# Prologue rows on two engines, later value products, an earlier transpose of the output, and a final sum on TensorE

## The edit

Rows of the prologue: GpSimd no longer normalises; two tiles of each batch go to VectorE and two to ScalarE, and the statistics are cut into more portions. Attention: the product of key block 3 moves to the first exponential item of the second step after, the others to the last three exponential items of the next step, and `turn_back` stands ahead of `max_rows`. Each product now counts in `s_pv`, and an exponential waits for the last product that reads its buffer. Final stage: the two routed rows of a token lie side by side in DRAM, three pairs are loaded ahead, and TensorE adds them and the shared row by products with the identity into PSUM, where VectorE and ScalarE read the sum.

```diff
 RING = 3
-ITEMS = (("max", 0), ("exp", 0), ("max", 1), ("exp", 1), ("max_rows", 0), ("turn_back", 0),
+ITEMS = (("max", 0), ("exp", 0), ("max", 1), ("exp", 1), ("turn_back", 0), ("max_rows", 0),
          ("max", 2), ("exp", 2), ("max", 3), ("exp", 3), ("max", 4), ("exp", 4))
...
+PRODUCTS = {("exp", 0): (2, 3), ("exp", 2): (1, 0), ("exp", 3): (1, 1), ("exp", 4): (1, 2)}
+LAST_READ = (0, 3, 0, 3, 2)
 EARLY = 2
...
         idx_cur = sb("idx_cur", [P, 2, 2, NT], I32)
-        picked = area(0, 4).rearrange("p (a k t c) -> p a k t c", a=2, k=2, c=C)
-        summed = area(4, 3).rearrange("p (a t c) -> p a t c", a=3, c=C)
+        picked = area(0, 6).rearrange("p (a t k c) -> p a t k c", a=3, k=2, c=C)
         final = area(7, 2).rearrange("p (a t c) -> p a t c", a=2, c=C)
...
         PAIRS = B // 2
+        def summed(n, t):
+            return ps[:, 2 * (n % 4) + t // NT, t % NT * C:(t % NT + 1) * C]
         def pair_of(t, n):
...
             return t[:, 4 * b:4 * b + 4, :] if isinstance(b, int) else t[:, bass.ds(4 * b, 4), :]
+        GROUPS = tuple(last for _, last in X_LOADS)
+        def rows_of_batch_ready(engine, b):
+            engine.wait_ge(s_root1, ROOT1_OPS * (1 + sum(b >= last for last in GROUPS)))
+            if b >= 2:
+                engine.wait_ge(s_xT, b - 1)
         y_flat = y_sb[:].rearrange("p t c -> p (t c)")
...
             sp.wait_ge(s_st, 5 * QUADS)
-            sp.wait_ge(s_pv, QUADS)
+            sp.wait_ge(s_pv, NT * QUADS)
             for e in range(E):
...
             def pick(n):
-                for k in range(2):
-                    at = (k * TILES + R * n) * P
-                    sp.dma_start(picked[:, n % 2, k], ys_dram[at:at + R * P].rearrange("(t p) c -> p t c", p=P)).then_inc(s_pick[n % 2], 16)
-            for n in range(2):
+                for h in range(2):
+                    at = 2 * (R * n + NT * h) * P
+                    sp.dma_start(picked[:, n % 3, NT * h:NT * h + NT].rearrange("p t k c -> p t (k c)"),
+                                 ys_dram[at:at + 2 * NT * P].rearrange("(t p k) c -> p t (k c)", p=P, k=2)).then_inc(s_pick[n % 3], 16)
+            for n in range(3):
                 pick(n)
             for n in range(PAIRS + 2):
-                if n + 2 < PAIRS:
-                    sp.wait_ge(s_comb, n + 1)
-                    pick(n + 2)
+                if n + 3 < PAIRS:
+                    sp.wait_ge(s_sum, n + 1)
+                    pick(n + 3)
                 if n >= 2:
...
             pool.iota(tag_i[:, 0:BLANKS], pattern=[[P, BLANKS]], base=2 * TILES * P, channel_multiplier=1)
-            pool.iota(tag_i[:, BLANKS:BLANKS + 2 * TILES], pattern=[[TILES * P, 2], [P, TILES]], base=0, channel_multiplier=1)
+            pool.iota(tag_i[:, BLANKS:BLANKS + 2 * TILES], pattern=[[1, 2], [2 * P, TILES]], base=0, channel_multiplier=2)
             chain(pool.iota(tag_i[:, BLANKS + 2 * TILES:], pattern=[[ROOM, E]], base=0, channel_multiplier=0))
...
             pool.tensor_copy(ident_bf[:], ident[:]).then_inc(s_const, 1)
-            groups = (2, 4, 8, 16)
-            def normal_rows(b):
-                pool.wait_ge(s_root1, ROOT_OPS * (1 + sum(b >= last for last in groups)))
-                if b >= 2:
-                    pool.wait_ge(s_xT, b - 1)
-                for t in range(NT):
-                    at = NT * b + t
-                    last = pool.tensor_scalar(xn[:, b % 2, t, :], x_sb[:, at, :], mv1[:, at, 0:1], rstd1[:, at:at + 1],
-                                              ALU.subtract, ALU.mult)
-                last.then_inc(s_xn, 1)
-            for b in range(4):
-                normal_rows(b)
             chain(pool.memset(blank, 0.0))
             pool.tensor_copy(blank[:, :, PLACE], tag_i[:, 0:BLANKS].rearrange("p (r o) -> p r o", o=1)).then_inc(s_zset, 1)
-            for b in range(4, B):
-                normal_rows(b)
             def mask(blocks, count):
...
                     return
-                ge(pool, s_pv, g - 2)
+                ge(pool, s_pv, NT * (g - 2))
                 q = (gs + 1) % 4
...
             expert_steps(pool, expert_tile)
-            for n in range(PAIRS + 1):
-                if n < PAIRS:
-                    par = n % 2
-                    pool.wait_ge(s_pick[par], 32 * (n // 2 + 1))
-                    pool.tensor_tensor(picked[:, par, 0], picked[:, par, 0], picked[:, par, 1], ALU.add).then_inc(s_sum, 1)
-                if n >= 1:
-                    ring = (n - 1) % 3
-                    pool.wait_ge(s_seedC, SEED_OPS * n)
-                    newton(pool, s_passed, s_newtC, NEWTON_OPS * (n - 1), rstd3[:, ring, :], root3[:, ring, 0, :], root3[:, ring, 2, :])
+            for n in range(PAIRS):
+                ring = n % 3
+                pool.wait_ge(s_seedC, SEED_OPS * (n + 1))
+                newton(pool, s_passed, s_newtC, NEWTON_OPS * n, rstd3[:, ring, :], root3[:, ring, 0, :], root3[:, ring, 2, :])
         @block.scalar
...
                     act.activation(part[:, b, s, 1, :], rest[:, b, s, :], ACT.Copy).then_inc(s_first[b][1], 1)
+            def normal_rows(b):
+                rows_of_batch_ready(act, b)
+                for t in range(NT // 2, NT):
+                    at = NT * b + t
+                    last = act.activation(xn[:, b % 2, t, :], x_sb[:, at, :], ACT.Identity, scale=rstd1[:, at:at + 1],
+                                          bias=shift1[:, at:at + 1])
+                last.then_inc(s_xn[1], 1)
+            normal_rows(0)
+            normal_rows(1)
             keep_xT(0)
             first_parts(0)
+            normal_rows(2)
             keep_xT(1)
             second_parts(0)
             keep_v(0)
             first_parts(1)
+            normal_rows(3)
             keep_xT(2)
             second_parts(1)
             keep_v(1)
             for b in range(3, B):
+                if b + 1 < B:
+                    normal_rows(b + 1)
                 keep_xT(b)
...
                             act.wait_ge(s_zero, 16)
-                        if n == 0:
-                            ge(act, s_pv, g - 1)
+                        if gs >= 2:
+                            act.wait_ge(s_pv, NT * (g - 2) + LAST_READ[n] + 1)
                         bank = pair_at(gs, "exp", n)
                         act.activation(pT[:, gs % 2, n, :], ps[:, bank:bank + 2, :].rearrange("p a b -> p (a b)"),
                                        ACT.Exp).then_inc(s_exp, 1)
                     if n == 0 and 0 <= gs - 2 < QUADS:
-                        act.wait_ge(s_pv, g - 1)
+                        act.wait_ge(s_pv, NT * (g - 1))
                         ge(act, s_tb, g - 3)
...
                 for t in range(R):
-                    last = act.activation(final[:, par, t, :], summed[:, n % 3, t, :], ACT.Identity,
+                    last = act.activation(final[:, par, t, :], summed(n, t), ACT.Identity,
                                           scale=rstd3[:, n % 3, t:t + 1], bias=shift[:, n % 3, t:t + 1])
...
             def turn_xn(b):
-                pe.wait_ge(s_xn, b + 1)
+                pe.wait_ge(s_xn[0], b + 1)
+                pe.wait_ge(s_xn[1], b + 1)
                 ge(pe, s_xT_sb, b - 1)
...
             def products(gs, g, kb):
-                buf, slot = (gs - 1) % 2, (gs - 1) % 4
+                buf, slot = gs % 2, gs % 4
                 bank = PV_BANKS[buf]
                 if kb == 0:
-                    pe.wait_ge(s_vcur, g)
-                    ge(pe, s_outT, g - 2)
+                    pe.wait_ge(s_vcur, g + 1)
+                    ge(pe, s_outT, g - 1)
                 if kb < 3:
-                    pe.wait_ge(s_masked, UNITS * g - 2 + kb)
+                    pe.wait_ge(s_masked, UNITS * g + 3 + kb)
                 for i in range(4):
                     rg, head = divmod(i, 2)
                     n, at = ((2 * head, 0), (2 * head + 1, 0), (4, 256 * head), (2 * head + 1, 384))[kb]
                     w = T - kb * P
                     last = pe.matmul(ps[32 * i:32 * i + 32, bank, kb * P:T], v_cur[:, slot, kb, i, :],
                                      pT[:, buf, n, 512 * rg + at:512 * rg + at + w], start=(kb == 0), stop=(kb == 3))
-                if kb == 3:
-                    last.then_inc(s_pv, 1)
+                last.then_inc(s_pv, 1)
             def step(gs, g):
...
                             turn_back(gs, g, bank)
-                    if kind == "exp" and n < 4 and 0 <= gs - 1 < QUADS:
-                        products(gs, g, n)
+                    if (kind, n) in PRODUCTS:
+                        late, kb = PRODUCTS[kind, n]
+                        if 0 <= gs - late < QUADS:
+                            products(gs - late, g - late, kb)
             quad_steps(pe, step)
...
             expert_steps(pe, expert_tile)
+            for n in range(PAIRS):
+                pe.wait_ge(s_pick[n % 3], 32 * (n // 3 + 1))
+                ge(pe, s_normal, n - 3)
+                for h in range(2):
```

(58 more changed lines are left out.)

## The program it belongs to

```python
# x: (16, 512, 128) fp32
x = x + layernorm(attention(layernorm(x)))
x = x + layernorm(ffn(layernorm(x)))

def attention(x):                      # 16 heads of 8, causal
    q, k, v = (x @ w_lat @ w_heads for each of q, k, v)     # latent width 32
    att = softmax(where(causal, q @ k.T / sqrt(8), -inf))
    return (att @ v) @ w_proj + b_proj

def ffn(x):                            # a shared GEGLU expert (256) and the top 2 of 12 experts (384)
    ys = geglu(x @ Ws1 + bs1) @ Ws2 + bs2
    w = softmax of the two largest of (x @ Wr + br) / 1.5
    return ys + sum over both e of w[e] * (geglu(x @ We1[e] + be1[e]) @ We2[e] + be2[e])
```

## Baseline

| | before |
|---|---|
| measured | 1329.92 us (1328.99 to 1334.1) |
| profiled execution | 1331.33 us, span 1329.6 us |
| busy share of the span | PE 81%, DVE 63%, ACT 59%, POOL 56% |

### Its profile

How to read it: one execution, slowest core, us unless ns; L and a number is a source line. 1 busy time by engine, 2 the same in 40 slices (tenths; PEclk the granted TensorE clock), 3 DMA queues, 4 the chain that set the end, 5 groups by cost and what they waited for, 6 DMA issues and landing times.

```text
span 1329.6 us, 31301 instructions
## 1 busy us (share of the span) xinstructions
PE 1074.7 (81%) x8260; PEld 609.2 (46%) x8260; DVE 834.0 (63%) x2078; ACT 780.5 (59%) x1334; POOL 740.0 (56%) x1480
## 2 busy tenths in 40 slices
PE   4569888988888898988877888855999999999400
PEld 2533232333232233332235556434888888888300
DVE  7457677777676767777738888522454454445396
ACT  2436666676666666666654676523666666666234
POOL 7935555555556555555420577773555555555485
PEclk9779999999999999999986999997999999999755
DMA  7802333233333332232134344442222222222373
GB/s 209 163 21 79 92 86 90 70 96 83 86 84 84 87 89 80 81 96 74 38 103 145 110 125 135 125 128 68 63 60 64 63 60 63 63 61 63 89 203 111
DMA packets 172139, 122.60 MB, mean 92 GB/s; under 512 B 33083, under 2 KB 164210, under 8 KB 171890
## 3 DMA queue, kind: packets, MB, share of 16 engines
q1 hardware_dynamic: 160850, 101.60, 29.2%
q0 software_dynamic: 8960, 18.50, 4.3%
q10 hardware_dynamic: 2272, 1.85, 0.6%
HBM read 65.82 MB, written 56.87 MB: 92 GB/s over the span
## 4 chain that ended last, share of the span: by engine, by line
PE 55%; DVE 23%; POOL 9%; issue 6%; ACT 3%; DMA 2%; DVEq 0%; SPq 0%; ACTq 0%; POOLq 0%
DVE maxima L1359 17%; PE ps L1258 8%; PE ps L1259 7%; PE ps L1270 7%; PE ps L1122 6%; PE ps L1069 5%; POOL xs_dram L731 4%; PE ps L1063 4%; PE ps L1092 3%; PE ps L1106 3%; PE ps L1054 2%; POOL row_area L630 2%; PE ps L1246 1%; PE ps L1209 1%; POOL pT_area L758 1%
## 5 line engine op out<-in xcount | busy, mean ns | idle before, releaser
L1359 DVE TENSOR_REDUCE maxima<-ps 128x8 f32<-128x1024 f32 x320 | 384.9, 1220 | 138.5 <-PE ps L1063 135.9
L834 ACT ACTIVATE pT_area<-ps 128x1024 f32<-128x1024 f32 x320 | 327.4, 1024 | 190.1 <-PE ps L1092 183.3
L643 POOL TENSOR_SCALAR_AFFINE_SELECT pT_area<-pT_area 128x256 f32<-128x256 f32 (+1 forms) x448 | 191.4, 441 | 203.9 <-ACT pT_area L834 201.6
L748 POOL DMA_INDIRECT ys_dram<-quad_area,place_cur x152 | 146.4, 963 | 165.7 <-issue 150.9
L1592 DVE SCALAR_TENSOR_TENSOR quad_area<-ps,be_cur,xnT 128x256 f32<-128x256 f32 x228 | 103.5, 481 | 156.2 <-ACT xnT L940 156.2
L1122 PE MATMUL ps<-pT_area,quad_area 128*32 128x512 f32 (+3 forms) x2048 | 197.0, 457 | 0.3 <-POOL pT_area L643 0.2
L1092 PE MATMUL ps<-quad_area 64*128 64x512 bf16 (+3 forms) x1024 | 126.5, 305 | 36.6 <-DVE maxima L1359 30.3
L1258 PE MATMUL ps<-quad_area 128*128 128x256 f32 x456 | 136.9, 382 | 1.3 <-ACT quad_area L932 1.3
L1259 PE MATMUL ps<-quad_area 128*128 128x256 f32 x456 | 136.2, 380 | 0.0
L1063 PE MATMUL ps<-quad_area 61*128 61x128 bf16 (+2 forms) x1792 | 128.6, 247 | 2.8 <-DVE maxima L1359 1.7
L940 ACT ACTIVATE xnT<-ps,be_cur 128x256 f32<-128x256 f32 x228 | 98.8, 466 | 49.6 <-PE ps L1259 49.6
(11 more groups left out here) (209 smaller groups left out, 1633.2 us busy)
## 6 DMA issues: line engine op xcount, KB each, us to landing
qk_dram<-split_area SPq DMA_DIRECT2D x192, 128.0 KB, 2.4
quad_area<-qk_dram SPq DMA_DIRECT2D x256, 96.0 KB, 2.4
row_area<-xs_dram SPq DMA_DIRECT2D x76, 130.0 KB
pT_area<-ys_dram SPq DMA_DIRECT2D x16, 512.0 KB, 5.6
pT_area<-in_L_ffn_We SPq DMA_DIRECT2D x12, 384.0 KB, 7.7
xn_dram<-v_all SPq DMA_DIRECT2D x16, 256.0 KB, 2.6
row_area<-xn_dram SPq DMA_DIRECT2D x16, 256.0 KB
outT_area<-xn_dram SPq DMA_DIRECT2D x16, 256.0 KB
```

Of the source, the lines that this page charges most:

```text
L643: return pool.affine_select(out=blocks, in_=blocks, compare_op=ALU.is_ge, fill=0.0, base=0, pattern=[[0, count], [1, P]], channel_multipli ...
L748: pool.indirect_dma_start(ys_dram, at, ys[:, ns % 2, h, :], None).then_inc(s_yst[ns % 2], 16)
L834: act.activation(pT[:, gs % 2, n, :], ps[:, bank:bank + 2, :].rearrange("p a b -> p (a b)"), ACT.Exp).then_inc(s_exp, 1)
L1359: dve.tensor_reduce(to, ps[:, bank:bank + 2, :].rearrange("p a (j k) -> p a j k", k=P), AX, ALU.max).then_inc(s_mxf, 1)
```

## Expected

The prediction took TensorE's own work to bound attention and the final stage, with GpSimd the last link in the old prologue. Its sum was 1330 - 34 - 4 + 4 = 1296 us, range 1272 to 1320.

## Timing with the edit

The kernel now needs 3.2% less time.

| | before | after |
|---|---|---|
| measured, median of 4 | 1330.67 us (1328.99 to 1334.1) | 1289.42 us (1288.51 to 1290.36) |
| ratio | 1 | 0.9683 [0.9665, 0.9701] |
| span of the profiled execution | 1329.6 us | 1286.7 us |

The change takes off 41 us.

A forecast was written before the change was run, and what follows sets the result against it.

The forecast's parts named there:

- -34, -4 and +4 us: Forecast terms: attention -34 us over 64 quads, prologue -4 us, final stage +4 us.
- the mechanism: Attention: output transposes run while VectorE reduces, wide products move to the second half; 0.5 to 0.6 us less per quad.
- TensorE's own sum would bound: Attention: with most of the 0.75 us wait per quad gone, TensorE's work sets the pace, 8.7 us per quad.
- its saving by all 64 quads: Attention: 0.5 to 0.6 us less in each of 64 quads, -34 us in total.
- the size too small: Prologue: rows quicker off GpSimd, but VectorE's statistics end later and ScalarE also carries the copies; -4 us.
- the wrong sign: Final stage: TensorE becomes the bound, making the stage slower by 4 us.
- the price of a product with the identity: Final stage: each fp32 matmul of 512 columns takes 1.10 us at the fast clock, 2.04 at the slow one.
- a slow first pair: Final stage: the first pair is slow after the idle gap, then the clock rises; part of the +4 us.
- The rival: Final stage: TensorE stays slow, 98 us instead of 56; with attention gaining only 10 us, 1358 us; slower given 0.07.

## Looking back

### Why the prediction was right in its sum and wrong in its parts

The forecast was 1296 us and 1289.42 us came, inside the range of 1272 to 1320. The sum hides three terms that missed: -34, -4 and +4 us were forecast for attention, prologue and final stage, and -22.6, -9.0 and -12.5 us came, with +1.2 us between. That they add up to nearly the forecast is luck.

**Main cause.** The change made three stages shorter, each by itself. Put back alone, the old attention (order and places) cost 25 us of the 41, the old final stage 9 and the old prologue 7. Each of these is good to 3 to 5 us, and together they are the whole.

**Attention: the mechanism right, a second source unseen, a cost left out.** The forecast took a quad at 9.2 us and said that transposes of the output no longer behind the second maximum, and wide products in the second half of a step, shorten each of 64 quads by 0.5 to 0.6 us. VectorE's wait for the turned output did go, a row of 38.9 us in 52 quads that the trace after no longer has. Over the first 60 quads 30.3 us were gained, 0.50 us a quad, close to that size, but a third of it came from the clock, below; the loop itself went from 36.89 to 35.65 us for four quads, 0.31 us a quad. The first step that failed is that TensorE's own sum would bound. It was still idle for 0.7 us of a quad (442 us busy in 480), where the forecast of 8.7 us a quad left it 0.45, and VectorE's reductions of 1.24 us were still 17.5% of the chain that ended last; one of them is the second maximum, for which the turn of the maxima now waits in place of the transposes (17.5 us of TensorE's waiting in 54 quads).

The second is the end of the stage, which the forecast priced at nothing by multiplying its saving by all 64 quads. The last three quads took 21.0 us where they had taken 13.3, and gave 7.7 us back. With the late products alone they took 17.3 us, with the early transposes alone 14.8. TensorE was also at 1.2 GHz for 10.2 of the 21.0 us (granted clock 0.77 on average from 634 to 656 us) and at 2.4 GHz throughout the 13.3; how much of the loss is the clock and how much the later products was not tried.

**Where the gain in the loops came from.** It has two sources, and the forecast named one. With three idle-filling products added to the kernel before, once in four quads, and order and places untouched, the last quad came 10.6 us earlier: the seven falls of TensorE's clock to 1.2 GHz, some 3.4 us long and about 1.55 us dear each, were gone. Six of them began right behind a wait of TensorE's weight loads of 1.15 us for the fifth maximum (0.87 us for its products), in the same step of the loop of four quads, the seventh at the end of the stage. So about 10.6 of the 30.3 us are clock, and 19.7 us are the shorter loop.

For the shorter loop both parts are needed: it is 37.0 us with neither, 36.46 us with the item order alone (products at their old places), 36.68 us with the late products alone and 35.65 us with both. With late products alone TensorE's transposes waited 43.6 us for the second maximum in 52 quads; with early transposes alone its scores by key waited 21.5 us for maxima in 53 quads. The waits of the kernel after have neither row. Either part alone ended the falls of the clock in the loops. The Trainium skill, page TensorE: Matmul & The Clock Gate, Part 1, says that a hardware block sets this clock from how busy TensorE has been lately; the trace agrees in so far as all five falls between 120 and 600 us begin within 0.5 us behind the loop's longest wait for products, and work put into that wait ended them.

The filled kernel also does more work there, so it shows that work in this place ends the falls, not which property of the wait brings them. The length of the wait does not decide by itself: with late products alone TensorE's products waited for the second maximum in each of 52 quads, 0.84 us on average and up to 0.94, and no fall came between 120 and 600 us. Nor had every loop a fall: seven of fifteen. What picks them was not tried.

**Prologue: the size too small.** The forecast saw the rows on VectorE and ScalarE, beside the statistics and the copies, as what would hold the gain to 4 us. In the trace after, TensorE's turn and projection bound the last batches at 1.7 us each, against 3.1 us for GpSimd's four rows, and the first maximum starts at 66.7 us instead of 76.4. With the rows on GpSimd again the kernel lost 7 us.

**Final stage: the wrong sign.** The step that failed is the price of a product with the identity. The forecast took 1.10 us, read from a chain where a single projection stood by itself, and so 6.6 us per pair against about 7 before, plus a slow first pair; these parts give about +2 us, and it wrote +4. Back to back the same shape took 0.86 us, 5.15 us per pair, and the first pair took 1.8 us more, not 5.6. So the eight pairs started within 37.9 us. Before, GpSimd's eight adds had started within 50.5 us, 7.2 us apart on average: 7.83 us from the second on, and 3.5 us between the first two. That difference of 12.6 us is the gain of the stage; the way in and out together took about 30 us in both kernels.

The chain before runs through GpSimd, whose add of 2.34 us and small operations filled a pair. VectorE's operations on two SBUF inputs and GpSimd's held each other up: a 128x8 operation of GpSimd took 1.1 us in place of 0.21 beside VectorE's add, and VectorE's 128x8 sum took 1694 ns on average, and 167 ns once the adds were on TensorE. The Trainium skill, page SBUF — State Buffer, section SBUF: two separate sides, says that such an operation and one of GpSimd that reads SBUF take a shared pair of ports as an exclusive lock; the trace agrees, 2.20 us for that sum when it began 0.15 us after GpSimd's add and 0.17 us without one. The rival, TensorE staying at its slow clock through the stage, did not happen: only the first two products, of two instructions each, were slow (3.55 us, and 1.72 for later ones).

Whether the new row layout in DRAM and the third pair loaded ahead add something to the final stage by themselves was not tried; the first sum starts 7.8 us after the last scatter, and started 8.5 us after it before.

### What to carry to other kernels

Where two engines hand work back and forth over a short ring, changing what stands behind the hand-over and moving work into the waits can pay together more than the two alone (1.4 us in a loop of four quads here, against 0.6 and 0.3), so try the pair. Work moved to a later step can also lengthen the way out of the pipeline: price that as a term of its own (the last three quads took 7.7 us more here). Before pricing a change, look at the clock in windows of 1 us over steps of one loop: two lengths for the same step (36.9 and 38.4 us) mean a hidden cost that a mean of 0.98 does not show. Take a loop's rate from loops that repeat, not from a mean that includes the end of the stage, and the price of an operation from a stretch where it runs back to back.

### What the runs showed of the hardware

- TensorE's clock fell to 1.2 GHz for about 3.4 us in a loop where TensorE was about 89% busy, behind a wait of 1.15 us of its weight loads and 0.87 us of its products; one of these falls cost 1.55 us. With 0.82 us of work put into that wait no fall was left from 120 to 600 us. With the item order back TensorE was 88.1% busy in those 480 us (158.73 and 264.31 us), its products waited up to 0.94 us in a quad, and there was none either, so neither the mean busy share nor the longest wait tells it alone.
- An fp32 product of 128x512 with the identity took 0.86 us back to back at the fast clock; a projection of that shape in the attention chain took 1.10 us.
- A GpSimd add of 128x1024 (fp32, both inputs in SBUF) held VectorE's 128x8 sum for 2.20 us, which took 0.17 us without it; the add itself took 2.34 us in every pair. GpSimd's 128x8 operations took 1.1 us in place of 0.21 beside VectorE's 128x1024 add.
